# Batched attention pooling: every chunk of x loaded in two transfers of 200 KB

### What is the reference?

```python
# queries (2048, 128), user_behaviors (2048, 200, 128), masks (2048, 200), all else float32
feats = concatenate([q, x, q - x, q * x], axis=-1)          # (B, 200, 512)
h = sigmoid(feats @ w1 + b1)                                # (B, 200, 80)
h = sigmoid(h @ w2 + b2)                                    # (B, 200, 40)
scores = where(masks != 0, h @ w3 + b3, NEG_LARGE)          # (B, 200)
out = sum(softmax(scores, axis=1)[..., None] * x, axis=1)   # (B, 128)
```

### What does the change do?

Every chunk, not only the first four, is loaded by two transfers: users 0 and 1, then users 2 and 3. Each of the 24 buffers has a semaphore for either half. TensorE's first layer of each chunk waits for the first half at its start, and for the second half ahead of its third user.

```diff
--- before.py
+++ after.py
@@ -18,7 +18,6 @@
 BLOCK = 16
 XBUF = 24
 AHEAD = 4
-HALVED = 4
 IDLE_ROUNDS = 8
 WBUF = 4
 
@@ -265,7 +264,7 @@
         in_early, in_mid, in_later = sem("in_early"), sem("in_mid"), sem("in_later")
         in_mask = [sem(f"in_mask{p}") for p in range(MASK_PIECES)]
         x_in = [sem(f"x_in{k}") for k in range(XBUF)]
-        x_half = [sem(f"x_half{k}") for k in range(HALVED)]
+        x_half = [sem(f"x_half{k}") for k in range(XBUF)]
         zeroed = sem("zeroed")
         mask_zeroed = sem("mask_zeroed")
         idle_set = sem("idle_set")
@@ -339,11 +338,9 @@
                 if i >= XBUF:
 
                     sp.wait_ge(pooled, ((i - XBUF) // BATCH + 1) * BATCH * CHUNK)
-                if i < HALVED:
-                    sp.dma_start(xs[:, i, 0:PAIR, :].rearrange("d u l -> d (u l)"), xT[i, :, 0:PAIR * L]).then_inc(x_half[i], 16)
-                    sp.dma_start(xs[:, i, PAIR:CHUNK, :].rearrange("d u l -> d (u l)"), xT[i, :, PAIR * L:CHUNK * L]).then_inc(x_in[i], 16)
-                else:
-                    sp.dma_start(xs[:, i % XBUF, :, :].rearrange("d u l -> d (u l)"), xT[i, :, :]).then_inc(x_in[i % XBUF], 16)
+                for n, landed in enumerate((x_half, x_in)):
+                    sp.dma_start(xs[:, i % XBUF, PAIR * n:PAIR * (n + 1), :].rearrange("d u l -> d (u l)"),
+                                 xT[i, :, PAIR * n * L:PAIR * (n + 1) * L]).then_inc(landed[i % XBUF], 16)
 
             def load_masks(p):
                 if p < MASK_BUF:
@@ -637,16 +634,13 @@
 
             def first_layer(i):
 
-                if i < HALVED:
-                    pe.wait_ge(x_half[i], 16)
-                else:
-                    pe.wait_ge(x_in[i % XBUF], 16 * (i // XBUF + 1))
+                pe.wait_ge(x_half[i % XBUF], 16 * (i // XBUF + 1))
                 if i >= 1:
                     pe.wait_ge(wx_ready, i)
                 for j in range(CHUNK):
                     n, m = divmod(j, PAIR)
-                    if i < HALVED and j == PAIR:
-                        pe.wait_ge(x_in[i], 16)
+                    if j == PAIR:
+                        pe.wait_ge(x_in[i % XBUF], 16 * (i // XBUF + 1))
                     if i == 0:
                         pe.wait_ge(wx_first, j + 1)
                     elif m == 0 and i % 2 == 0:
```

### Where does the old version spend its time?

How to read it: one execution, slowest core, us unless ns; L and a number is a source line. 1 busy time by engine, 2 the same in 40 slices (tenths; PEclk the granted TensorE clock), 3 DMA queues, 4 the chain that set the end, 5 groups by cost and what they waited for, 6 DMA issues and landing times.

```text
span 149.8 us, 7689 instructions; the slowest of 8 cores (147.7 to 149.8 us)
## 1 busy us (share of the span) xinstructions
PE 144.0 (96%) x3032; PEld 91.6 (61%) x3032; DVE 116.7 (78%) x594; ACT 117.1 (78%) x342; POOL 117.6 (78%) x158
## 2 busy tenths in 40 slices
PE   6799999999999999999999999989999999999993
PEld 2266767666665667666665666656666666666672
DVE  6942645799797979798797979797787979799640
ACT  3097869788897989878897989868897988888821
POOL 0999947989898998989798999989797998982000
PEclk9999999999999999999999999999999999999999
DMA  5899975988978688877986898765799787740010
GB/s 106 202 280 259 312 238 139 275 254 242 276 231 284 191 252 234 245 185 205 278 242 206 261 278 253 214 202 166 222 277 246 239 219 266 205 144 4 4 33 9
DMA packets 13108, 31.39 MB, mean 210 GB/s; under 512 B 1800, under 2 KB 3720, under 8 KB 13072
## 3 DMA queue, kind: packets, MB, share of 16 engines
q1 hardware_dynamic: 13072, 30.90, 71.2%
HBM read 30.76 MB, written 0.13 MB: 206 GB/s over the span
## 4 chain that ended last, share of the span: by engine, by line
PE 89%; DMA 7%; issue 1%; SPq 1%; DVE 0%
PE bank L664 45%; PE bank L677 14%; PE bank L692 14%; DMA xs<-in_xT 7%; PE bank L781 5%; PE bank L726 4%; PE bank L730 4%; PE bank L759 2%; PE bank L704 1%; PE bank L708 0%; PE bank L742 0%; PE bank L790 0%; SPq L343 0%; SPq L333 0%; DVE pooled_last L623 0%
## 5 line engine op out<-in xcount | busy, mean ns | idle before, releaser
L491 ACT ACTIVATE t<-bank,bias 128x200 f32<-128x200 f32 x256 | 88.4, 437 | 18.3 <-PE bank L664 12.7
L664 PE MATMUL bank<-xs,wx 128*32 128x200 f32 (+1 forms) x1536 | 81.1, 336 | 1.6 <-DMA xs<-in_xT 0.8
L600 DVE SCALAR_TENSOR_TENSOR xs<-xs,bank 128x200 f32<-128x200 f32 x224 | 65.4, 353 | 3.7 <-PE bank L781 3.7
L664 PEld LDWEIGHTS bank<-xs,wx 128*32 128x32 f32 (+1 forms) x1536 | 48.4, 105 | 30.1 <-issue 15.7
L422 POOL TENSOR_TENSOR wx<-wx_raw,w_xbc 128x320 f32<-128x320 f32 x63 | 55.3, 878 | 5.0
L412 POOL TENSOR_TENSOR wx_raw<-early_sb,later_sb 128x320 f32<-128x320 f32 x48 | 34.8, 726 | 0.0
L677 PE MATMUL bank<-t,mid_sb 128*32 128x400 f32 x248 | 27.9, 499 | 0.2 <-issue 0.2
L692 PE MATMUL bank<-t,w_rest 128*32 128x200 f32 x496 | 28.0, 332 | 0.0
L441 ACT ACTIVATE t<-bank,bias 128x400 f32<-128x400 f32 x31 | 18.7, 604 | 6.9 <-PE bank L677 6.1
L692 PEld LDWEIGHTS bank<-t,w_rest 128*32 128x32 f32 x496 | 17.4, 110 | 4.8
L600 DVE DVE_READ_ACCUMULATOR xs<-xs,bank 128x1 f32 x224 | 17.6, 79 | 0.0
(11 more groups left out here) (59 smaller groups left out, 81.2 us busy)
## 6 DMA issues: line engine op xcount, KB each, us to landing
xs<-in_xT SPq DMA_DIRECT2D x60, 400.0 KB, 5.0
natural_sb<-in_natural SPq DMA_DIRECT2D x8, 256.0 KB, 5.6
xs<-in_xT SPq DMA_DIRECT2D x8, 200.0 KB, 5.9
natural_sb<-in_natural SPq DMA_DIRECT2D x8, 160.0 KB, 5.4
valid_i<-in_masks SPq DMA_DIRECT2D x32, 18.8 KB
later_sb<-in_later SPq DMA_DIRECT2D x1, 204.5 KB, 6.0
early_sb<-in_early SPq DMA_DIRECT2D x1, 194.0 KB, 3.0
mid_sb<-in_mid SPq DMA_DIRECT2D x1, 112.5 KB, 6.5
```

Source lines behind the costliest of these rows:

```text
L491: last = nc.scalar.activation(t1[:, i % T1BUF, j, :], z1_of(i, n)[:, m * L:(m + 1) * L], ACT.Tanh, bias=bias1[:, j, i:i + 1], scale=0.5)
L600: nc.vector.scalar_tensor_tensor(x_of(u), x_of(u), 1.0, wide_of(q)[c][:, m * L:(m + 1) * L], ALU.mult, ALU.mult, accum_out=pooled_sb[:, u: ...
L664: last = nc.tensor.matmul(z1_of(i, n)[at:at + units, m * L:(m + 1) * L], wx[:, i % WBUF, j, h:h + units], x_of(i * CHUNK + j), start=True, ...
```

### What were the times without the change?

| | before |
|---|---|
| median of 3 runs | 151.97 us (151.31 to 152.6) |
| profiled execution, its own time | 151.61 us |
| its span, slowest core (5) | 149.8 us |
| spans of the eight cores | 147.7 to 149.8 us |
| granted TensorE clock, all cores | 0.998 to 1.000 |
| busy: TensorE | 144.0 us, 96% |
| busy: VectorE / ScalarE / GpSimd | 116.7 / 117.1 / 117.6 us, 78% each |
| DMA: moved, mean rate | 31.39 MB, 210 GB/s |
| transfers of x | 8 of 200 KB, then 60 of 400 KB |

### What was expected?

The prediction took TensorE, busy 96% of the span, to bound the kernel. With -0.3 to 0 us at the start and 0 to +1 us from occasional late halves, it forecast 152.2 us, range 151.2 to 154.3.

### What happened to the run time?

Slower: a run takes 2.6% more time than it did.

The changed kernel takes 1.0259 times the time of the kernel before (95% interval 1.021 to 1.0309): 154.97 to 155.99 us beside 151.31 to 152.6 us, and 155.58 us for the profiled execution.

A forecast was written before the change was run, and what follows sets the result against it.

The forecast's parts named there:

- TensorE sets the end: Whole kernel: TensorE is busy 96% of the span; the change touches neither matmuls nor bytes, only waits and transfer price.
- The extra wait costs nothing that shows: First layer of chunk 3, already halved with the extra wait in its middle: 24 matmuls take 1.02 us, no visible cost.
- 0 to 0.34 us gained at the start: Ahead of chunk 4, the first newly split: its first half lands earlier, taking 0 to 0.34 us off the path.
- The share of the DMA engines rises to at most 0.98; halves may land late: Steady stage: short rows raise the share from 0.83 to at most 0.98; occasional late halves cost 0 to +1 us.
- The strongest way to slower, 155 us: Steady stage: share fills to 0.98, halves miss the 7.3 us lead, 0.05 us per chunk over 60; slower by over 1%: 0.28.
- Sum: Whole kernel: -0.3 to 0 us at the start, 0 to +1 us from occasional late halves, giving 152.2 us.

### Why was the prediction wrong?

It gave 152.2 us and 151.2 to 154.3; measured were 154.97 to 155.99 us, 1.0259 times the time before (1.021 to 1.0309).

**The main cause.** In the changed kernel TensorE stands still, some tens of microseconds apart, for its own instructions, and most of that came in with the added wait in the middle of every first layer. The instructions come in blocks of 16 KB, 256 instructions, on the DMA engines that carry x, and TensorE uses one block up in 6.0 us. In the changed kernel 23 of 153 fetches started over 3.7 us after the block's edge, beside 7 of 158 before, and idle times that nothing releases grew from 1.6 to 10.0 us over the eight cores. Counted from record to record, the pauses at block edges grew on the slowest core by 3.1 of the 3.8 us that it lost past 31 us. Of the sixteen places past 30 us where no TensorE record starts for over 0.42 us, fifteen are at the same place modulo 256 in the stream, and end 2.2 to 2.9 us after the late packet began. That much is shown by the traces; and when 115 more warm-up matmuls moved the edges, the pauses near 81 us went from every core and others came at the new edges. With the extra waits in the middle of the first layer and nothing else changed the kernel took 1.0195 times the time; with the halved transfers and nothing else 1.0048 (0.9997 to 1.01), which may be nothing. So most of the loss came in with the waits. It isn't their place in the middle alone either: with both waits at the layer's start and the halves kept it was still 1.0148, though there only 8 of 18 pauses of over 0.42 us stand at block edges, while the same number of wait instructions at the start with whole transfers was 0.9954.

**What stays open** is why a wait instruction inside the layer delays a fetch. It is not the length of the stream nor only the place of its block edges (26 instructions more ahead of the work and nothing else changed: 0.9998; 57 waits more at the layers' start, whole transfers: 0.9954), and not that the added wait still has something to wait for (two long-met waits ahead of the fourth user: 1.01, interval 1.0061 to 1.0139). That a wait inside the layer keeps the sequencer from running ahead is a guess; no record shows the sequencer.

Why halves with start waits cost 1.48%, when each alone costs nothing clear, is open too.

Step by step:

- *TensorE sets the end, and the change can act only through waits on x, the extra waits and the transfers' price.* The list was right and the loss came from an entry on it, but the fetch of instructions was on no list.
- *The extra wait costs nothing that shows: chunk 3 (the fourth) has it already, and its 24 matmuls take 1.02 us.* This is the step that failed. As a price per wait it holds: after the change the first layers that follow each other in the start still take 1.01 to 1.03 us each, and the steps of two chunks stay at 4.0 and 4.3 us. But one layer says nothing of what happens once in 256 instructions, and with the waits alone the kernel took 1.95% longer (0.96 to 2.95%), through fetches that started late.
- *0 to 0.34 us gained at the start.* The 0.34 us that TensorE had waited ahead of chunk 4 were gone, but the slowest core waited 2.2 us for an earlier half and began chunk 4 1.08 us later than before. By chunk 12 it was only 0.14 us behind, so the start neither gave nor cost. Two of eight cores show such a wait; in the run with the transfers alone, where the same transfers are issued, none waited longer than 0.94 us before 20 us. It may be scatter; one profile can't settle it.
- *The share of the DMA engines rises to at most 0.98; halves may land late.* The share rose from 0.83 to 0.88 in the long stage: the price of short rows was read from the start, at 241 GB/s, where in the steady stage two packets of 1,600 bytes took 7% more than one of 3,200 (186 and 175 ns). Halves landed earlier than chunks had (4.7 and 5.1 us), and no matmul waited for x past 20 us on the slowest core.
- *The strongest way to slower, 155 us: short rows fill the DMA engines, and halves land after the 7.3 us between issue and use.* The size was right by luck (155.58 us in the profiled execution). Its mechanism isn't in the trace: the share stayed at 0.88, and no matmul waited for x past 20 us on the slowest core.
- *Sum.* It had -0.3 to 0 us for the start and 0 to +1 us for late halves. Measured on the slowest core, the start gave about 0, late halves gave 0 past 20 us, and the term that was missing, late instruction fetches, was about +3 us, of a span 4.0 us longer.

### What carries over to other kernels?

Where TensorE is kept busy by small matmuls (here 96% of the span), its own instruction stream is traffic on the DMA engines with a deadline: count its instructions, look at the queue of kind "instruction", and read "issue" idle times of TensorE that stand in the middle of a run of like matmuls as a missed block before looking for a data wait. Here a wait that was met at once was free in every layer that one looks at, and still cost 1 to 2% of the kernel; keep waits out of the inner loop where one at its start will do, and measure, since here the start waits were free with whole transfers and not with halved ones. The gain to be had from a split transfer is bounded by the gap it can fill, here 0.34 us in 150.

### What did the runs show of the hardware?

- A fetch of 16 KB took 0.9 to 2.2 us on its engine before and after, and TensorE went on 1.2 to 1.6 us after its end as a rule. From start of fetch to the next instruction that is 2.2 to 2.9 us out of a block's 6.0.
- The delay from a block's edge to the start of the fetch was 2.2 us on the mean before, with 0.5 MB of data issued and not yet moved at that moment, which took about 2 us to start; but one fetch came at once with 432 KB ahead of it and another after 4.4 us with 467 KB. So the backlog alone doesn't tell which fetch is late.
- Splitting a chunk by partitions (2 x 64) made each 3,200-byte packet 20% longer (210 and 175 ns), the data queue's share 83.5% in place of 71.2%, and the kernel 5.35% slower; splitting it along the rows cost 0.5% (1.0048, interval 0.9997 to 1.01). The Trainium skill, "DMA: Bandwidth & Descriptors", section "Rules for kernel authors", advises against two transfers to disjoint halves of the partitions, because they share the same engines and serialize. The run agrees that nothing is gained; that each packet takes longer as well is this run's own number.
